# An attention and mixture-of-experts layer on one core: the routed tokens in three groups of 6, 6 and 4 batches

## The diff under test

The routed tokens are split into groups of 6, 6 and 4 batches, which take 31, 31 and 23 tiles, 85 in all. The first group is routed in iteration 14, the second in iteration 15, and the third behind the loop, its slots in three pieces after the tiles 4, 7 and 10. Three shared chunks come before the tiles and five behind them. The combines of chunks 0 to 2 are placed among the tiles of the second group, those of chunks 3 and 4 among the tiles of the third, and those of 5, 6 and 7 among and behind the late shared chunks. `route_slots` is split into three functions with the same steps, and the number of scan steps in `route_counts` follows the group's size. The core of the diff:

```diff
 NEX = NE + 1
-NG = 2
-GT = NT // NG
-GB = NB // NG
-SLOTS = 2 * GT + NE - 1
+GB = (6, 6, 4)
+NG = len(GB)
+GT = tuple(b * TT for b in GB)
+GT0 = tuple(sum(GT[:g]) for g in range(NG))
+GTX = max(GT)
+SLOTS = tuple(2 * t + NE - 1 for t in GT)
+SLOT0 = tuple(sum(SLOTS[:g]) for g in range(NG))
+SLX = max(SLOTS)
+NTILES = sum(SLOTS)
+TILE_GROUP = [g for g in range(NG) for _ in range(SLOTS[g])]
 TRI = 3
-NTR = SLOTS // TRI
-NTILES = NG * SLOTS
-SH1 = 5
+TRIPLES = [(g, j, min(TRI, SLOTS[g] - j)) for g in range(NG) for j in range(0, SLOTS[g], TRI)]
+TILE_AT = [(k, m) for k, (_, _, n) in enumerate(TRIPLES) for m in range(n)]
+SH1 = 3
+EARLY = 5
...
+        ROUTE_AT = {NB - 2: 0, NB - 1: 1}
...
             keep_tokens(NB - 1)
-            for n in range(13, 2 * GT):
+            for n in range(13, 2 * GT[0]):
                 scatter(0, n)
-            scatter_ready(1)
-            for n in range(2 * GT):
-                scatter(1, n)
+            for g in range(1, NG):
+                scatter_ready(g)
+                for n in range(2 * GT[g]):
+                    scatter(g, n)
 
             pool.wait_ge(pv_ok, NB * G)
             for g in range(NG):
+                upto = sum(1 for a, _, _ in TRIPLES if a <= g)
                 for n in range(2):
-                    pool.wait_ge(ys_st[n], 16 * len(range(n, (g + 1) * NTR, 2)))
-                for n in range(2 * GT):
+                    pool.wait_ge(ys_st[n], 16 * len(range(n, upto, 2)))
+                for n in range(2 * GT[g]):
                     gather(g, n)
 
...
+            def route_starts(g):
...
+            def route_slots(g):
...
+                dve.tensor_copy(SLOT[:, rows, :], spot).then_inc(slot_ok, 1)
...
+            def route_owners(g):
...
-                if isinstance(i, int) and i == NB - 2:
+                if isinstance(i, int) and i in ROUTE_AT:
                     dve.wait_ge(lo_ok, NB)
                     dve.wait_ge(hi_ok, NB)
-                    route_top(0)
-                    route_weights(0)
+                    route_top(ROUTE_AT[i])
+                    route_weights(ROUTE_AT[i])
...
-                if isinstance(i, int) and i == NB - 2:
-                    route_counts(0, PM)
+                if isinstance(i, int) and i in ROUTE_AT:
+                    route_counts(ROUTE_AT[i], PM)
...
-                if isinstance(i, int) and i == NB - 2:
+                if isinstance(i, int) and i in ROUTE_AT:
                     dve.wait_ge(pv_ok, (NB - 2) * G)
-                    route_slots(0)
+                    route_starts(ROUTE_AT[i])
+                    route_slots(ROUTE_AT[i])
+                    route_owners(ROUTE_AT[i])
...
-                if SH1 <= c < NCH // 2:
+                if SH1 <= c < EARLY:
...
-                    if c < SH1 or c >= NCH // 2:
+                    if not SH1 <= c < EARLY:
...
+            COMBINE_AT = ([SLOT0[1] + 14 + 7 * c + 2 * k for c in range(GT[0] // CT) for k in range(2)]
+                          + [SLOT0[2] + 14 + 5 * c + 2 * k for c in range(EARLY - GT[0] // CT) for k in range(2)])
...
-            route_top(1)
             shared(0)
-            route_weights(1)
+            route_top(2)
             shared(1)
-            route_counts(1, RM)
+            route_weights(2)
+            route_counts(2, RM)
...
-                if i == 0:
-                    route_slots(1)
-                if i >= SLOTS + 22 and i % 2 == 0 and i < SLOTS + 22 + 16:
-                    n = (i - SLOTS - 22) // 2
-                    combine(n // 2, n % 2)
+                if i == 4:
+                    route_starts(2)
+                if i == 7:
+                    route_slots(2)
+                if i == 10:
+                    route_owners(2)
+                if i in COMBINE_AT:
+                    combine(COMBINE_AT.index(i) // 2, COMBINE_AT.index(i) % 2)
             for c in range(SH1, NCH):
                 shared(c)
                 if c > SH1:
                     residual(c - 1)
+                if c > EARLY:
+                    combine(c - 1, 0)
+                    combine(c - 1, 1)
             residual(NCH - 1)
-            for c in range(NCH // 2, NCH):
-                for k in range(2):
-                    combine(c, k)
+            for k in range(2):
+                combine(NCH - 1, k)
...
             shared_up(0)
             pe.wait_ge(ge_ok, NB)
-            pe.wait_ge(sel_ok, 2)
-            count_routes(RM)
             for c in range(1, SH1):
                 shared_up(c)
                 shared_down(c - 1)
+                if c == 1:
+                    pe.wait_ge(sel_ok, NG)
+                    count_routes(NG - 1, RM)
             tokens_T(0)
             tokens_T(1)
             shared_down(SH1 - 1)
```

More of the change, by code:

```diff
@@ L49 @@
 C_FULL = C_ONES + P
-C_SLOT = C_FULL + GT
-C_LATER = C_SLOT + SLOTS
+C_SLOT = C_FULL + GTX
+C_LATER = C_SLOT + SLX
 C_ALL = C_LATER + NE
@@ L100, in layer_kernel @@
         zero = sb("zero", [P, D])
-        GW = sb("GW", [P, NG, GT, 2])
-        SLOT = sb("SLOT", [P, NG, GT, 2], mybir.dt.int32)
-        EID = sb("EID", [1, NG, SLOTS], mybir.dt.int32)
+        GW = sb("GW", [P, NT, 2])
+        SLOT = sb("SLOT", [P, NT, 2], mybir.dt.int32)
+        EID = sb("EID", [1, NTILES], mybir.dt.int32)
         up_raw = sb("up_raw", [P, NEX, 2 * F])
@@ L130, in layer_kernel, with route_buffers @@
         temps = rcs[:, :, :, :].rearrange("p c n t -> p (c n t)")
-        def by_tile(at):
-            return temps[:, at:at + GT * NE].rearrange("p (t e) -> p t e", t=GT)
-        gate, hot_0, hot_1, sel, pos = (by_tile(k * GT * NE) for k in range(5))
         LEAD = NE
-        scan_a, scan_b = (temps[:, 5 * GT * NE + k * (LEAD + GT) * NE:5 * GT * NE + (k + 1) * (LEAD + GT) * NE]
-                          .rearrange("p (t e) -> p t e", t=LEAD + GT) for k in range(2))
+        def route_buffers(g):
+            n, big = GT[g], GTX * NE
+            tiles_ = [temps[:, k * big:k * big + n * NE].rearrange("p (t e) -> p t e", t=n) for k in range(5)]
+            size = (LEAD + GTX) * NE
+            scans = [temps[:, 5 * big + k * size:5 * big + k * size + (LEAD + n) * NE]
+                     .rearrange("p (t e) -> p t e", t=LEAD + n) for k in range(2)]
+            return tiles_, scans
         def wide(g):
-            return vx_flat[:, TT * H * 32:2 * TT * H * 32] if g == 0 else ut_flat
+            return vx_flat[:, TT * H * 32:2 * TT * H * 32] if g < 2 else ut_flat
         ps = ctx.enter_context(nc.psum_tensor("ps", [P, 8, 512], F32))
@@ L297, in iteration @@
                 if isinstance(i, int) and NBUF * 3 <= i < NBUF * 4:
-                    per = SLOTS // NBUF
                     for g in range(NG):
-                        sp.dma_start(xs_v[g][:, (i - 9) * per:(i - 8) * per, :],
-                                     zero[:, :].rearrange("p (o d) -> p o d", o=1).broadcast_to([P, per, D])).then_inc(zero_st, 16)
+                        lo, hi = SLOTS[g] * (i - 9) // NBUF, SLOTS[g] * (i - 8) // NBUF
+                        sp.dma_start(xs_v[g][:, lo:hi, :], zero[:, :].rearrange("p (o d) -> p o d", o=1)
+                                     .broadcast_to([P, hi - lo, D])).then_inc(zero_st, 16)
                 if not isinstance(i, int) or NBUF <= i < NBUF + NEX:
@@ L307, in _, with tiles_through @@
             run(sp, iteration)
+            def tiles_through(k):
+                return sum(n for _, _, n in TRIPLES[:k + 1])
             def load(k):
-                if k % NTR == 0:
-                    sp.wait_ge(sc_st[k // NTR], 16 * 2 * GT)
+                g, j, n = TRIPLES[k]
+                if j == 0:
+                    sp.wait_ge(sc_st[g], 16 * 2 * GT[g])
                 if k >= 2:
-                    sp.wait_ge(tx_ok, TRI * (k - 1))
-                sp.dma_start(XS[:, k % 2, :, :], xs_v[k // NTR][:, TRI * (k % NTR):TRI * (k % NTR + 1), :]).then_inc(xs_ld[k % 2], 16)
+                    sp.wait_ge(tx_ok, tiles_through(k - 2))
+                sp.dma_start(XS[:, k % 2, 0:n, :], xs_v[g][:, j:j + n, :]).then_inc(xs_ld[k % 2], 16)
             def save(k):
-                sp.wait_ge(tde_ok, TRI * (k + 1))
-                sp.dma_start(ys_v[k // NTR][:, TRI * (k % NTR):TRI * (k % NTR + 1), :], YS[:, k % 2, :, :]).then_inc(ys_st[k % 2], 16)
+                g, j, n = TRIPLES[k]
+                sp.wait_ge(tde_ok, tiles_through(k))
+                sp.dma_start(ys_v[g][:, j:j + n, :], YS[:, k % 2, 0:n, :]).then_inc(ys_st[k % 2], 16)
             for g in range(G):
@@ L325, in _ @@
             load(1)
-            for k in range(NG * NTR):
-                if k + 2 < NG * NTR:
+            for k in range(len(TRIPLES)):
+                if k + 2 < len(TRIPLES):
                     load(k + 2)
@@ L376, in scatter_ready @@
                 pool.wait_ge(slot_ok, g + 1)
-                pool.wait_ge(keep_ok, (g + 1) * GB)
-                pool.wait_ge(zero_st, 16 * 2 * NBUF)
+                pool.wait_ge(keep_ok, sum(GB[:g + 1]))
```

(103 more changed lines are left out.)

41 lines of the change are left out of this document (20 added, 21 removed).

## What the kernel has to compute

```python
x = x + attention(layernorm(x))              # 16 heads of 8, rotary embedding, softmax
xf = layernorm(x).reshape(4096, 128)
gates = sigmoid(xf @ Wg)                     # 8 experts
vals, idx = top_k(gates, 2)
vals = vals / vals.sum(-1)
w = zeros(4096, 8); w[token, idx] += vals
shared = silu(xf @ Ws1) * (xf @ Ws3) @ Ws2   # 128 -> 256 -> 128
h = silu(xf @ We1[e]) * (xf @ We3[e])        # for every routed expert e
routed = einsum(h, We2, w)
return x + (shared + routed) / 3
```

## The kernel as it stood

| | |
|---|---|
| median of three runs | 563.02 us (559.42 to 564.30) |
| profiled execution, its own time | 558.53 us |
| span of the profile | 556.7 us |
| mean granted clock of TensorE | 0.925 |
| PE busy | 469.6 us (84%) |
| DVE busy | 388.8 us (70%) |
| POOL busy | 343.9 us (62%) |
| ACT busy | 287.8 us (52%) |
| expert products up, L1285 | 624 matmuls, 83.6 us |
| scatters, L369 | 64, 62.4 us |
| gathers, L386 | 64, 62.3 us |

### One profiled run, no edit

How to read it: one execution, slowest core, us unless ns; L and a number is a source line. 1 busy time by engine, 2 the same in 40 slices (tenths; PEclk the granted TensorE clock), 3 DMA queues, 4 the chain that set the end, 5 groups by cost and what they waited for, 6 DMA issues and landing times. The chain is left out here.

```text
span 556.7 us, 12163 instructions
## 1 busy us (share of the span) xinstructions
PE 469.6 (84%) x3582; PEld 364.4 (65%) x3582; DVE 388.8 (70%) x988; ACT 287.8 (52%) x701; POOL 343.9 (62%) x535
## 2 busy tenths in 40 slices
PE   4689999999999999799798697698799999999400
PEld 3356777667767776567575564367799999996300
DVE  5588999988898888489599772445665655794331
ACT  2017676776677666467466385322355555553000
POOL 4787668767777677468377027671677037743773
PEclk9759999999999999799899799699899999999855
DMA  5522211322233127266312001111255335544222
GB/s 149 138 53 59 55 37 33 87 60 67 52 87 85 37 58 177 72 170 156 87 33 58 1 9 44 37 53 57 82 146 145 108 104 138 144 115 123 72 71 66
DMA packets 61862, 46.29 MB, mean 83 GB/s; under 512 B 7408, under 2 KB 57840, under 8 KB 61808
## 3 DMA queue, kind: packets, MB, share of 16 engines
q1 hardware_dynamic: 57712, 37.22, 26.2%
q0 software_dynamic: 4096, 8.40, 5.3%
HBM read 15.97 MB, written 16.52 MB: 58 GB/s over the span
## 5 line engine op out<-in xcount | busy, mean ns | idle before, releaser
L763 DVE TENSOR_REDUCE MX<-ps 128x2 f32<-128x512 f32 x256 | 169.0, 685 | 37.1 <-PE ps L1031 34.1
L517 ACT ACTIVATE PR<-ps 128x512 f32<-128x512 f32 x256 | 146.3, 595 | 82.3 <-PE ps L1048 81.0
L1031 PE MATMUL ps<-KZ,QK 96*128 96x512 f32 x256 | 121.2, 480 | 14.3 <-DVE MX L763 9.4
L1048 PE MATMUL ps<-QK,KZ 104*128 104x256 f32 x512 | 115.8, 311 | 10.7 <-DMA QK<-MT 9.2
L1048 PEld LDWEIGHTS ps<-QK,KZ 104*128 104x128 f32 x512 | 92.0, 194 | 43.1 <-issue 17.5
L386 POOL DMA_INDIRECT PR<-ys,SLOT x64 | 62.3, 973 | 53.6 <-issue 32.1
L417 POOL TENSOR_SCALAR KZ<-QK,cst 128x256 fp32r<-128x256 f32 x192 | 88.7, 477 | 0.0
L1285 PE MATMUL ps<-tok,VX 128*128 128x128 f32 x624 | 83.6, 278 | 5.3 <-DVE VX L948 5.3
L369 POOL DMA_INDIRECT xs<-XN,SLOT x64 | 62.4, 976 | 32.2 <-issue 18.8
L1285 PEld LDWEIGHTS ps<-tok,VX 128*128 128x128 f32 x624 | 77.0, 194 | 5.8 <-DVE VX L948 5.8
L1031 PEld LDWEIGHTS ps<-KZ,QK 96*128 96x128 f32 x256 | 51.7, 203 | 31.5 <-DVE MX L763 13.5
(11 more groups left out here) (113 smaller groups left out, 651.3 us busy)
## 6 DMA issues: line engine op xcount, KB each, us to landing
QK<-HL SPq DMA_DIRECT2D x192, 64.0 KB, 2.1
xs<-zero SPq DMA_DIRECT2D x6, 832.0 KB, 6.4
HL<-xs SPq DMA_DIRECT2D x26, 192.0 KB
ys<-late SPq DMA_DIRECT2D x26, 192.0 KB
up_raw<-in_w_up SPq DMA_DIRECT2D x9, 256.0 KB, 2.7
out<-X SPq DMA_DIRECT2D x8, 256.0 KB, 2.7
dn_raw<-in_w_down SPq DMA_DIRECT2D x9, 128.0 KB, 2.6
QK<-MT SPq DMA_DIRECT2D x64, 8.0 KB
```

What stands on the lines that cost most here:

```text
L517: act.activation(PR[:, h % 8, :, :], ps[:, SB + (pb + h) % 3, :].rearrange("p (a t) -> p a t", a=TT), ACT.Exp, scale=SCALE).then_inc(ex_ok, 1)
L763: dve.tensor_reduce(MX[:, qt, 2 * hp:2 * hp + 2], ps[:, SA + u % 2, :].rearrange("p (h k) -> p h k", h=2), op=ALU.max, axis=AX.X).then_inc ...
L1031: mm(ps[:, SA + u % 2, :], QK[0:KA, pa, 0, g, qt * P:(qt + 1) * P], KZ[0:KA, pa, g, j:j + 2, :], start=True, stop=True).then_inc(sa_ok, 1)
L1048: last = mm(ps[:, SB + (pb + h) % 3, kt * S:(kt + 1) * S], KZ[0:KB, pb, g, j, kt * P:(kt + 1) * P], QK[0:KB, pb, 0, g, :], start=True, sto ...
```

## Measured

The edit saved 3.1% of the run time.

The changed kernel takes 544.79 us (median of four runs, 543.92 to 546.70) against 563.16 us for the kernel before in the same comparison (559.42 to 564.30). The ratio is 0.969, with a 95% interval of 0.964 to 0.974: 3.1% faster, some 17 us. The profiled execution took 545.06 us and its span is 543.3 us. Ratios compare only the runs within 1.5% of a kernel's fastest, while a time given in us is the median of all its runs, so the two can differ by an us or two.

A forecast was written before the change was run, and what follows sets the result against it. PE was taken to bound the tiles, POOL's scatters the front and shared chunks the tail. Tiles ending 2 us later (10 - 4 - 4) against 15 us gained behind gave 13 us less, about 550 us, range 542 to 558.

The forecast's parts named there:

- the limits of each stretch: Before the tiles POOL's scatters, in the tiles PE, fully busy at clock 1.00, behind them the shared chunks.
- Seven more tiles at 1.44 us, all on the path: Expert tiles: padding each group separately makes 78 tiles 85, 10 us more on PE.
- Routing the second group in the last iteration delays the last batches by 4 to 5 us: Last iteration with scores: routing steps go ahead of the normalisation on DVE, and later batches wait for attention rows.
- The strongest objection: Routing delays later batches some 12 us, first tiles save nothing, five chunks run at half clock: near 568 us.
- Eight scatters fewer and two chunks fewer let the first tile start about 4 us earlier in sum: Before the tiles: eight fewer POOL scatters save 10 us, two fewer chunks let PE follow; 4 us earlier after the delay.
- The slots in pieces save about 4 us of PE's stall: In the tiles: working out the last group's slots in pieces stalls PE about 4 us less; no row priced it.
- Behind the tiles the five chunks and not the gathers set the end; last combine near 30 us: Tail: chunks 27 us plus 3 for queued combines, gathers end near 25; from some 45 us, gain 15 us.

## Afterwards

### Why the prediction held

The forecast was 550 us, 13 us less, in a range of 542 to 558; the kernel took 544.79 us, 17 to 18 us less. The direction, the limits of each stretch and the order of the terms held. The gain was forecast too small by 4 to 5 us.

The main cause of the gain is the tail behind the expert tiles. The kernel before closed with 32 gathers in a row on POOL, 1.25 us each, while the shared chunks left PE and DVE work for some 17 us of it; the last combine started 44.7 us behind the last tile. With 4 instead of 8 batches in the last group, 16 gathers are left, and the last combine starts after 28.5 us, behind five shared chunks that now set the end. Leaving 16 of the 32 gathers out of the kernel before, and nothing else, brought it to 543.28 us (ratio 0.964), with a tail of 24.9 us; going back to two groups of 8 in the changed kernel brought back a tail of 44.7 us and 565.33 us.

- *Seven more tiles at 1.44 us, all on the path.* Right as far as the trace tells, as no run took away the seven tiles alone. Tiles run at 1.45 us; with fewer stalls in them (below), the stretch grew from 119.2 to 126.0 us.
- *Routing the second group in the last iteration delays the last batches by 4 to 5 us.* Right: their rows were kept 4.6 us later against a common point. Part of it is clock: PE stood 3.18 us and the products behind ran at 1.2 GHz, 1.94 us instead of 1.07. The strongest objection, 12 us of delay and a time near 568 us, did not come true. With this routing moved behind the loop the rows were ready 5 us earlier, but the tiles took 9.8 us longer and the kernel 549.45 us; so paying in that iteration was the cheaper way.
- *Eight scatters fewer and two chunks fewer let the first tile start about 4 us earlier in sum.* Right, by 5.1 us: 4.6 us of delay, and 9.7 us less from the kept rows to the first tile. The chunks had to move for that. With five chunks first, the first tile came 9.9 us later and the kernel took 554.52 us.
- *The slots in pieces save about 4 us of PE's stall, a guess.* Near in size, and as nothing had priced it, by luck: beyond 1.45 us a tile, the tiles carried 6.1 us before and 2.7 us after, 3.4 us less; with the pieces put together, in the changed kernel, 3.0 us came back in the trace (549.11 us). Before, PE stood 3.78 us while DVE worked out the slots, with half clock behind it.
- *Behind the tiles the five chunks and not the gathers set the end; last combine near 30 us.* Right in kind: with 8 of the 16 gathers left out the tail stayed at 28.4 us and the time at 545.34 us. The term mis-sized was here: I took 27 us for the chunks and 3 us for combines that queue behind them. PE was through with the chunks 26.3 us behind the tiles and the last combine started 2.1 us later, at 28.5 us, since only one other combine (2.3 us) stood ahead of it, and 0.9 us of that ran while PE was still at work.

Those terms, as measured, come to 14.5 us, and the last combine and store took 1.4 us less in that pair of executions, 16 in all. So of the 4 to 5 us by which the gain was forecast too small, about 1.2 lie in the tail, 1.4 in the last combine and store, which the forecast did not count, and 0.3 in front of the last tile. The rest up to 17 or 18 us lies within the spread of the kernel before (559.42 to 564.30 us); no run here assigns it to a part of the change. The profiled execution of before lay below its kernel's median, but the sum was built from differences inside it.

The pieces of the change do not add up one by one. Three chunks first and slots in pieces, with groups of 8, gave 565.33 us, slower than the kernel before (ratio 1.007): in its profiled execution, which took 5 us more than its median, PE stood 9.99 us for the scatters, came back at half clock, and waited 4.9 us again in the middle. In the changed kernel, with its groups of 6, 6 and 4, each of the two pays: five chunks first, or the slots in one go, cost time there.

### What to carry to other kernels

- Where one engine issues a long row of small transfers behind the main stage, the size of the last group sets the end, and it can be read off beforehand: the number of transfers times their issue interval, against the work left for the other engines. Make the last group just small enough that both end together; here 16 gathers (about 25 us with landing) and five chunks (about 28 us) do, and fewer gathers bring nothing.
- Work that can be placed freely belongs where another engine is the limit. Count it at both ends: moved from the front to the tail, two chunks made the front 9.9 us shorter and the tail 3.7 us longer.
- A block of small steps on a helper engine can cost the main engine nearly its length: 3.7 us of DVE in one go made the tiles 3.0 us longer here. Cut it up, or put it where the main engine has other things to do.

### What the runs showed of the hardware

- An indirect DMA of 128 rows keeps POOL 0.94 to 0.96 us in most cases (up to 1.35 us in a few) and the next in a row starts 0.30 us later, scatter or gather; 32 of them are 40 us. In the changed kernel a gather landed 2.6 us after its issue (median of 64). The Trainium skill ("DMA: Bandwidth & Descriptors", section "Issuing engine by pattern") gives indirect transfers to GpSimd; in the traces of both kernels all 128 run there, one after the other.
- Waits of PE of 2.45, 2.97, 3.18 and 3.40 us, at a granted clock of 1.00 (2.4 GHz) when they began, were each followed by products at 0.50 or 0.51, which is 1.2 GHz (a tile's eight products up 2.08 instead of 1.06 us, and 1.94 instead of 1.07 us for those of the attention). Waits of about 1.5 us in front of the first tile were followed by products at full clock or near it (1.16 us). The length of the wait alone does not say when the clock falls: behind a wait of 3.78 us in the kernel before, the first tile's products still took 1.16 us and only the next tile's 1.91 us, while behind the same wait in the kernel before with 16 gathers left out they took 2.08 us at once.
- Behind the wait of 2.97 us a tile's products up and down, a transpose and the next products up took 4.07 us from start to start; the same ones at full clock, in the same trace, 2.34 us. So that stall cost some 1.7 us more than itself, worked out from these two.
